# Window attention with a recurrent layer behind it: the rows of reciprocals are issued ahead of two loads of x

### What does this kernel compute?

```python
def conv(x, w_q, w_k, w_v, w_o, b_o, rel_bias):      # x: normalised over c, (16, 112, 112, 128) f32
    xw = ...                                          # windows of 7 x 7 = 49 tokens, 4096 of them
    q, k, v = (xw @ w_q) * HS ** -0.5, xw @ w_k, xw @ w_v     # 8 heads of HS = 16
    attn = softmax(einsum('bhnd,bhmd->bhnm', q, k) + bias)
    o = einsum('bhnm,bhmd->bhnd', attn, v)
    return o @ w_o + b_o                              # back in the order of x

x = x + conv(layernorm(x), ...)
t = tokens(x)
Wx = batchnorm(layernorm(t) @ W.T) * gamma + beta     # statistics over all tokens
y_t = sigmoid(Wx_t + y_{t-1} @ V.T)                   # along the 12544 tokens of an image
return t + y
```

### What was edited?

SyncE waits for the reciprocals and writes them to rows before it issues the two loads of x, where it did so behind them. The wait for the written rows and the broadcast load stay behind the loads of x.

```diff
                 if exists(s - 1):
 
+                    sp.wait_ge(rsp_ready, s)
+                    sp.dma_start(rows.rearrange("h (k e) -> (h k) e", e=SPC), rsp[:, :]).then_inc(row_in, 16)
                     if exists(s - 3):
                         sp.wait_ge(rec_out[1 - par], 16 * nth(half, par, -3))
                     sp.dma_start(rec[1 - par][:, :, 0:C], at_strip(x, s - 1)).then_inc(x_kept[1 - par], 16)
...
                     sp.dma_start(xs[par][:, :, :], at_strip(x, s + 4)).then_inc(x_in[par], 16)
                 if exists(s - 1):
 
-                    sp.wait_ge(rsp_ready, s)
-                    sp.dma_start(rows.rearrange("h (k e) -> (h k) e", e=SPC), rsp[:, :]).then_inc(row_in, 16)
                     sp.wait_ge(row_in, 16 * s)
                     sp.dma_start(rden[:, :], bass.AP(rows.tensor, rows.offset, [[ST, NH], [0, HS], [1, ST]]))\
                         .then_inc(rden_in, 16)
```

### What does the profiler show before the change?

One profiled execution on the slowest core, in us unless ns is written; L12 is line 12 of the kernel. 1 busy time (PEld: TensorE's weight loads), 2 busy tenths in 40 slices (PEclk: granted clock), 3 DMA queues, 4 the chain that ended last, 5 costly groups with the idle time before them and its releaser, 6 DMA issues. The chain is left out here.

```text
span 5587.1 us, 260286 instructions
## 1 busy us (share of the span) xinstructions
PE 5388.1 (96%) x103687; PEld 4266.7 (76%) x103687; DVE 4344.0 (78%) x8904; ACT 4104.5 (73%) x9010; POOL 3900.2 (70%) x2071
## 2 busy tenths in 40 slices
PE   7999999999999999999999999999999998899987
PEld 5777777777777777777777777777777776788776
DVE  6888888888888888888888888888888887233333
ACT  6777777777777777777777777777777775555554
POOL 5888888888888888888888888888888887000000
PEclk9999999999999999999999999999999999899999
DMA  4555555555555555555555555555555554899998
GB/s 118 156 155 158 152 161 156 155 161 154 156 159 153 158 158 155 157 156 154 161 153 155 159 154 157 155 155 159 153 156 155 155 160 129 340 415 415 406 376 322
DMA packets 544184, 1050.54 MB, mean 188 GB/s; under 512 B 99730, under 2 KB 301442, under 8 KB 544130
## 3 DMA queue, kind: packets, MB, share of 16 engines
q1 hardware_dynamic: 544130, 1049.79, 59.7%
HBM read 522.97 MB, written 314.70 MB: 150 GB/s over the span
## 5 line engine op out<-in xcount | busy, mean ns | idle before, releaser
L307 POOL TENSOR_TENSOR lg<-lg,mx 113x784 f32<-113x784 f32 x1024 | 1673.7, 1634 | 25.3 <-DVE mx L621 24.6
L615 DVE TENSOR_TENSOR lg<-s_bank,bias 113x784 f32<-113x784 f32 x1024 | 994.2, 971 | 526.0 <-PE s_bank L388 462.7
L472 ACT ACTIVATE pT<-p_bank 98x784 f32<-98x784 f32 x1024 | 843.6, 824 | 635.9 <-PE p_bank L372 605.7
L621 DVE TENSOR_REDUCE mx<-lg 113x16 f32<-113x784 f32 x1024 | 993.4, 970 | 56.9
L372 PE MATMUL p_bank<-identity,lg 113*98 113x113 f32 x8192 | 962.3, 260 | 4.5 <-ACT ou L484 2.3
L287 POOL TENSOR_TENSOR oT<-ou,rden 128x784 f32<-128x784 f32 x256 | 533.0, 2082 | 607.0 <-DMA rden<-rden_rows 607.0
L372 PEld LDWEIGHTS p_bank<-identity,lg 113*98 113x98 f32 x8192 | 839.9, 127 | 94.4 <-issue 61.9
L280 POOL TENSOR_TENSOR rs<-tok_var,minus_half 112x14 f32<-112x14 f32 x261 | 676.2, 2591 | 222.8 <-DVE tok_var L573 211.1
L885 ACT ACTIVATE y<-bbank,c_col,a_col 128x256 f32<-128x256 f32 x816 | 459.8, 564 | 345.5 <-PE bbank L847 308.2
L954 DVE TENSOR_TENSOR yo<-bbank,xr 128x512 f32<-128x512 f32 x392 | 262.3, 689 | 521.4 <-DMA out<-yo 371.5
L388 PEld LDWEIGHTS s_bank<-kB,qT 32*49 32x49 f32 x32768 | 384.7, 118 | 358.0 <-issue 285.2
(11 more groups left out here) (107 smaller groups left out, 9508.8 us busy)
## 6 DMA issues: line engine op xcount, KB each, us to landing
xr<-x_rec SPq DMA_DIRECT2D x102, 2048.0 KB, 15.7
x_rec<-rec SPq DMA_DIRECT2D x256, 784.0 KB, 5.3
va<-vv SPq DMA_DIRECT2D x1024, 192.0 KB
xs<-in_x SPq DMA_DIRECT2D x256, 392.0 KB, 4.8
rec<-in_x SPq DMA_DIRECT2D x256, 392.0 KB, 4.7
rden<-rden_rows SPq DMA_DIRECT2D x256, 392.0 KB
out<-yo SPq DMA_DIRECT2D x98, 1024.0 KB, 11.3
va<-vv SPq DMA_DIRECT2D x512, 8.0 KB
```

The lines of the kernel that those rows point to most:

```text
L307: nc.gpsimd.tensor_tensor(lv, lv, mx[d % 2][:, :, None].to_broadcast([QR, NH * GP, N]), ALU.subtract).then_inc(shifted, 1)
L472: nc.scalar.activation(pT[d % 2][:, :].rearrange("p (w n) -> p w n", n=N), p_bank[0:N2, :, :].rearrange("p g (w n) -> p (g w) n", n=64)[:, ...
L615: nc.vector.tensor_tensor(lg[d][:, :, :, :], s_bank[0:QR, :, 0:GP * N2].rearrange("p j (g e) -> p j g e", g=GP), bias[:, :, None, :].to_br ...
L621: nc.vector.tensor_reduce(mx[d % 2][:, :], lg[d][:, :, :, :].rearrange("p j g (h m) -> p (j g h) m", m=N), AX_X, ALU.max).then_inc(max_rea ...
```

### How long did it take before?

| what | value |
|---|---|
| median of 3 executions | 5590.09 us (5576.33 to 5599.39) |
| profiled execution, its time and span | 5589.3 us, 5587.1 us |
| granted TensorE clock | 0.995 of full speed |
| busy: PE, DVE, ACT, POOL | 96%, 78%, 73%, 70% |
| POOL busy in slices 2 to 33 of 40 | 8 tenths |
| DMA busy in the same slices | 4 to 5 tenths |
| POOL idle before L287 | 607.0 us, of a wait for rden |

### What did the forecast say?

TensorE was taken to bound the attention stage, at 18.3 us a strip. About half of its 22 us wait for oT and almost none of the 67 us for rec gave 5590 - 10 = 5580 us, range 5545 to 5602 us.

### Faster or slower?

Change in run time: -1.3%.

The kernel takes 5510.59 us (median of 6 runs, 5498.16 to 5518.98) where the kernel before took 5585.01 us in 6 runs beside it: ratio 0.9866, 95% interval 0.9842 to 0.9891, that is 1.3% faster. The profiled execution took 5517.36 us, with the clock granted at 0.996 of full speed.

A forecast was written before the change was run, and what follows sets the result against it.

The forecast's parts named there:

- The gain in GpSimd's wait: Attention stage, GpSimd: broadcast starts 2 to 3 us sooner, most of its 2.4 us wait a strip for reciprocals goes.
- The loads of x have time to spare: Attention strips: the two loads of x go about 0.5 us later and have several microseconds to spare.
- TensorE's direct wait for oT: Attention, TensorE waiting for the multiplication's product: 22 us over 256 strips, about half of it counted as gain.
- TensorE's wait for VectorE's addition into rec: Attention, TensorE waiting for VectorE's addition behind the bias addition: 67 us at most over 256 strips, almost none counted.
- The rival on the faster side: Attention: VectorE is freed, up to 60 us go, ending near 5530 us; faster by over 0.5% got 0.28.
- The rival on the slower side: Two GpSimd operations delay the bias addition, about 0.3 us in half the strips, 5628 us; slower by over 0.5% got 0.12.

### Why was the prediction wrong?

The main cause: the reciprocals come sooner, so GpSimd's multiplication is over before VectorE begins its bias addition (in 236 of 249 strips), and the two no longer hold each other up. The addition is now held by GpSimd's subtraction instead, which ends about 0.5 us sooner than the multiplication did. The strips between 60 and 4560 us became 18.30 - 18.04 = 0.26 us shorter on average, 66 us for 256 strips. Places in a strip are counted from the start of the projection of v on TensorE. With the transfers exactly as in the changed kernel and only the start of the multiplication held, the time went to 5498 us (start 0.9 us ahead of the bias addition), 5649 us (0.3 us ahead) and 5552 us (0.2 us behind it); the change itself took 5511 us and the kernel before 5585 us. The kernel before, with its transfers in the old order and the bias addition cut to 16 of 128 channels of one token in seven, took 5501 us; that also takes 0.9 us of work a strip off VectorE, which the runs with the held multiplication do not. The kernel before had the multiplication spread over just this stretch, from 4.4 to 6.6 us of the strip where the bias addition comes at 5.6 us.

- **The gain in GpSimd's wait: right.** The forecast was that the rows would be issued 1.3 us sooner, that the broadcast would start 2 to 3 us sooner, and that most of GpSimd's wait would go. In the strips shown the rows went 1.25 us sooner, and the wait fell from 390.8 to 90.1 us in 3000. The broadcast was issued even 5.58 - 2.09 = 3.5 us sooner after the end of the reciprocal, more than forecast, but with the loads of x directly in front of it, it took 1.7 us longer to arrive.
- **The loads of x have time to spare: right.** Between 1000 and 4000 us no engine waits for them in the trace after.
- **TensorE's direct wait for oT, the product of the multiplication: undersized.** The forecast took half of a 22 us term. In 23 of 53 strips of the kernel before (between 1500 and 2480 us) the bias addition was ahead of the multiplication, and those strips took 0.21 us more than 17.95: 0.21 x 23/53 x 256 = 23 us. All of it went, since the multiplication now starts at least 1.1 us ahead of the addition in every strip looked at, and mostly 2 us and more.
- **TensorE's wait for VectorE's addition into rec: this is the step that failed.** The forecast had the term as 67 us at most and counted almost none of it, because the bias addition would only meet GpSimd's subtraction instead of its multiplication. It does meet the subtraction, and its mean length is even a little longer (1886 against 1843 ns). But that mean hides what counts: before, the addition took 1.08 us in some strips and 2.37 us on average in the 26 that lost time here; now it takes 1.86 us on average there (1.47 to 2.38). It ends 0.95 us after the GpSimd operation that holds it. The subtraction that it meets now starts at 4.7 to 5.5 us and takes 1.50 us, the multiplication that it met in those strips started at 4.9 to 5.6 us and took 1.86 us, and only an end of it behind 6.56 us costs anything. The 26 of 53 strips lost 0.49 us each, 0.49 x 26/53 x 256 = 62 us; after the change all strips together lose 0.09 x 256 = 23 us. So this term gave about 39 us and not none. With the 23 us above that makes 62 us from the sampled strips. Counted over 250 strips of each trace, the first term is 20 us and this one 71 - 25 = 46 us; together they make 66 of the 72 us that the whole attention stage shows.
- **The rival on the faster side came nearest.** The prediction named VectorE set free, with up to 60 us and an end near 5530 us, which lies below its own range (5545 to 5602 us). The kernel came out faster still, though VectorE was not set free: its addition is held in every strip looked at, only not long enough to matter in most. The rival on the slower side, the bias addition held up by two of GpSimd's operations in a row in half the strips, was all but absent: in 246 of 249 strips of the trace after, the addition ends 0.95 us behind the first of the two, and it is the next GpSimd operation, the accumulation L295, that waits (2.96 instead of 2.1 us), where GpSimd now has the time. In three strips, where the addition started just as the multiplication ended, it ended only behind the subtraction, and they took about 0.5 us more.

The profile before had what was needed. The bias addition lay between 1.08 and 2.78 us for one and the same work, and the multiplication between 1.85 and 2.83 us: a spread like that in both of two engines, at the same place of the strip, points to a loss that depends on order, and the question to ask of a change in timing is what the new order will be, strip by strip.

### What carries over to other kernels?

When two engines show the same operation at its shortest time in some rounds and at nearly twice that in others, lay the starts and the ends of both side by side for some fifty rounds before pricing a change in timing: the loss may be decided by which of the two is ahead by some tenths of a microsecond. Sooner is then not always better, nor later worse. Here a start of the multiplication at 4.7 us was as good as one at 3.2, 5.3 gave the slowest kernel of all, and 5.8 a faster one again.

A wait that is not on the critical path can still set the order in which two other engines collide. Price it by what the collision costs the engine that bounds the kernel, not by its own length.

### What did the runs show of the hardware?

That VectorE's bias addition, with its two inputs in SBUF, and GpSimd's operations of the same kind exclude each other for their whole length was seen in every kernel. The one behind is not slowed but stopped, and its recorded time has the wait in it: the bias addition ended 0.94 us after the multiplication both when it had started 0.9 us before that end and when it had started 1.6 us before it. An addition of 16 elements a partition took 1.87 us beside a multiplication of 1.86 us, and 0.17 us alone; GpSimd's multiplication took 2.59 us, 0.2 us behind a bias addition of 1.08 us, and 1.86 us alone. VectorE's additions with one input in PSUM, L588 and L595, showed none of it: they lay between 0.55 and 0.69 us before and after.

The rows of reciprocals, 24.5 KB written by SyncE's queue, had landed 2.0 us (1.6 to 2.1) after their issue without the two loads of x in front of them, and 4.5 us (3.8 to 5.2) after it with them, the medians between 1000 and 4000 us. From its issue to the start of the multiplication that waits for it, the broadcast of 392 KB took 6.9 us directly behind the two loads, and 5.4 us when they had been issued some 5 us ahead of it, again the medians.
